# Opening loads of the attention moved into the projection stage, and a graph product in three f16 passes

**Trace summary.** The page is one execution under the profiler, slowest core; times in us unless marked ns, Lnnn a source line. Parts: engine busy times, 40 slices in busy tenths (PEclk is TensorE's granted clock), DMA queues, the critical chain, the costliest instruction groups (busy, mean ns, idle before and its releaser), DMA issues. The chain is left out here.

```text
span 3233.4 us, 47036 instructions
## 1 busy us (share of the span) xinstructions
PE 3075.2 (95%) x17388; PEld 1169.2 (36%) x17388; DVE 2052.4 (63%) x2869; ACT 1424.2 (44%) x979; POOL 1159.3 (36%) x1174
## 2 busy tenths in 40 slices
PE   6988999999999999999897999999999999999996
PEld 2433444444444444444343222222222222222222
DVE  5743333333333333333256999999999999999996
ACT  2322111111111111111245776777777776777773
POOL 3332444444444444444342233333333333323332
PEclk9998999999999999999898999999999999999998
DMA  7766777777777777776323999999999999999997
GB/s 176 200 154 158 184 185 182 186 185 185 186 183 182 183 186 182 181 182 171 103 69 86 190 208 201 215 210 211 214 205 218 203 215 199 212 210 211 214 200 141
DMA packets 496457, 595.40 MB, mean 184 GB/s; under 512 B 362864, under 2 KB 371056, under 8 KB 496304
## 3 DMA queue, kind: packets, MB, share of 16 engines
q0 software_dynamic: 121936, 411.37, 59.1%
q1 hardware_dynamic: 374368, 181.99, 24.1%
HBM read 197.92 MB, written 41.94 MB: 74 GB/s over the span
## 5 line engine op out<-in xcount | busy, mean ns | idle before, releaser
L1264 DVE SCALAR_TENSOR_TENSOR w_w<-mask_tile,w_w 128x1024 f32<-128x1024 int8 x1024 | 1187.3, 1215 | 10.1 <-ACT w_w L1229 8.9
L1229 ACT ACTIVATE w_w<-w_psD,neg_unit 128x2048 f32<-128x2048 f32 x512 | 1007.6, 1968 | 394.1 <-PE w_psD L1346 286.2
L1360 PE MATMUL w_psO<-w_w,feats 128*64 128x512 f32 x4096 | 993.9, 606 | 0.0
L1191 POOL DMA_DIRECT2D w_partial<-w_w x464 | 398.7, 860 | 919.9 <-DVE w_w L1264 772.7
L626 PE MATMUL a_psS<-hT_hi,a_gT 128*128 128x512 f16 x2048 | 620.3, 381 | 29.2 <-DVE a_maxes L693 14.9
L661 ACT ACTIVATE a_scores<-a_scores,a_neg_max 128x4096 f32<-128x4096 f32 x32 | 118.7, 3709 | 814.2 <-DVE a_neg_max L699 814.2
L693 DVE CUSTOM_DVE_ANT_0 a_scores<-a_psS,a_adj,a_row_scale 128x512 f32<-128x512 f32 x256 | 192.0, 750 | 404.2 <-PE a_psS L626 334.4
L588 POOL TENSOR_SCALAR a_flags<-a_strip 128x1024 int8<-128x1024 f32 x128 | 357.7, 2794 | 187.1 <-DMA a_strip<-adjT 184.7
L1360 PEld LDWEIGHTS w_psO<-w_w,feats 128*64 128x64 f32 x4096 | 250.2, 136 | 397.3 <-issue 320.5
L704 DVE SCALAR_TENSOR_TENSOR a_p_lo<-a_scores,a_p_hi 128x1024 f16<-128x1024 f32 x128 | 156.8, 1246 | 370.3 <-ACT a_p_hi L667 370.3
L626 PE MATMUL a_psS<-hT_lo,a_gT 128*128 128x512 f16 x1024 | 390.1, 381 | 0.0
(11 more groups left out here) (180 smaller groups left out, 2071.4 us busy)
## 6 DMA issues: line engine op xcount, KB each, us to landing
w_partial<-w_w POOLq DMA_DIRECT2D x512, 512.0 KB, 6.6
a_strip<-adjT POOLq DMA_DIRECT2D x128, 512.0 KB, 5.4
a_adj<-adj SPq DMA_DIRECT2D x128, 512.0 KB, 4.7
mask_dram<-a_flags POOLq DMA_DIRECT2D x128, 128.0 KB, 2.9
mask_tile<-mask_dram SPq DMA_DIRECT2D x32, 512.0 KB, 7.2
q_xh<-x POOLq DMA_DIRECT2D x32, 256.0 KB, 3.3
g_dram<-q_g_rows POOLq DMA_DIRECT2D x32, 256.0 KB, 4.5
a_x_in<-x POOLq DMA_DIRECT2D x32, 256.0 KB, 3.7
```

The source lines that it names most:

```text
L1191: pool.dma_start(partial[:, q % 2, chain, :, :], w[:, g % WS, DMA_HEADS[0]:GH, :], accum_op=ALU.add).then_inc(dma_added[q % 2][chain], 16)
L1229: act.activation(w[:, slot, :, :], psD[:, :].rearrange("p (a m) -> p a m", a=GH), ACT.Exp, scale=res["neg_unit"][:, :]).then_inc(exped, 1)
L1264: dve.scalar_tensor_tensor(out=w[:, slot, heads, :], in0=mask_tile[:, i, k % MASK_BLOCKS, :].unsqueeze(1).broadcast_to([P, 2, MC]), scalar ...
L1360: mm = pe.matmul(psO[pair][F * i:F * i + F, :], feats[:, k, F * head:F * head + F], w[:, slot, 2 * pair + i, :], start=(k == 0), stop=(k = ...
```

**Timings so far.**

- time, median of 3 runs: 3235.11 us (3233.96 to 3236.62)
- profiled execution, time: 3234.99 us
- profiled execution, span: 3233.4 us
- TensorE busy over the span: 3075.2 us, 95%
- VectorE, ScalarE, GpSimd busy: 63%, 44%, 36%
- mean DMA rate over the span: 184 GB/s
- stretch 150 to 218 us (projection): TensorE busy, DMA share: 67.91 of 68 us, 0.59
- stretch 218 to 232 us (boundary): TensorE busy: 0.96 of 14 us
- stretch 232 to 1540 us (attention): TensorE busy: 1291.88 of 1308 us
- stretch 1598 to 1725 us (graph product): TensorE, VectorE, ScalarE, GpSimd busy: 125.31, 61.55, 55.30, 58.48 of 127 us

**Computes.**

```python
# layer 0
h = relu(layernorm(x))
scores = (h @ W_Q) @ (h @ W_K).T * adj / sqrt(512)
x = x + softmax(scores, axis=1) @ (h @ W_V)
# layer 1, for each of 8 heads
h = relu(layernorm(x))
feats = h @ kernels[head]                      # 512 -> 64
a_s, a_n = feats @ attn_self[head], feats @ attn_neigh[head]
dense = exp(-(a_s[:, None] - a_n[None, :]) ** 2) * (adj > 0)
dense = dense / (dense.sum(axis=1, keepdims=True) + EPS)
out[head] = dense @ feats + biases[head]
x = x + relu(concat(out))
```

**Change tried.** The tiles for adj, the transposed g, and the weights' scale now live through all stages. SyncE issues the attention's opening loads after the h transposes of block 24 of the projection, and TensorE and SyncE no longer wait for `projected` when the attention begins. The layer-1 weights are loaded in the projection into the place of W_V, scaled by their largest entry, split into two f16 parts there, and stored to DRAM. The graph product loads these parts, splits h in the same way (ScalarE computes it twice, VectorE subtracts), transposes both parts on TensorE in f16, and multiplies in three f16 passes. The mask tile and one tile of the aggregation reuse the new lasting tiles.

```diff
 def project_rows(...)          # SyncE
+            def load_for_attention():
+                sp.wait_ge(product, DT)
+                sp.wait_ge(g_high, 4)
+                for part in range(2):
+                    sp.dma_start_transpose(res["gT"][:, 0, part, :].rearrange("p (t n) -> p t n", n=P),
+                                           res["g_dram"][0, :, part, :]).then_inc(res["g_loaded"][0], 16)
+                for q in range(CHUNKS // 2):
+                    cols = slice(2 * q * CHUNK, (2 * q + 2) * CHUNK)
+                    sp.dma_start(res["spare"][:, cols], res["adj"][0:P, cols]).then_inc(res["adj_loaded"][q], 16)
             for t in range(DT):
                 turn_weights(t)
+            sp.dma_start(wv[:, :, :], res["wk1"].rearrange("(t p) n -> p t n", p=P)).then_inc(k_loaded, 16)
             for b in range(BLOCKS):
                 turn_h(b)
+                if b == ATTEND_AT:          # 24
+                    load_for_attention()
+            sp.wait_ge(k_high, DT)
+            sp.wait_ge(k_low, DT)
+            sp.dma_start(res["wk1_dram"], k_parts).then_inc(k_stored, 16)
+            sp.wait_ge(k_stored, 16)
             sp.sem_inc(res["projected"], 1)
...
+            def high_wk1(t):                # ScalarE, steps 18 to 21
+                act.wait_ge(m_low, 1)
+                act.wait_ge(k_step, DT + 5)
+                act.activation(k_parts[:, 0, t, :], wv[:, t, :], ACT.Copy, scale=k_inverse[:, :]).then_inc(k_high, 1)
...
 def attend(...)                # SyncE and TensorE
-            sp.wait_ge(res["projected"], ENGINES)
-                if b:
+                if b and not (isinstance(b.number, int) and b.number == 0):
...
-            pe.wait_ge(res["projected"], ENGINES)
...
 def graph_rows(...)            # ScalarE
+                act.activation(h_rows[:, b % 2, 0, :], xin[:, b % XS, :], ACT.Relu, bias=shift[:, b:b + 1],
+                               scale=rstd[:, b:b + 1]).then_inc(h_high, 1)
...
-                act.activation(hT[:, b % 2, :], psT[b % 2][:, :], ACT.Copy).then_inc(hT_copied, 1)
+                act.activation(hT[:, b % 2, 0, :], psT[b % 2][0][:, :], ACT.Copy).then_inc(hT_high, 1)
...                             # VectorE
+            def low_part(b):
+                dve.wait_ge(h_high, b + 1)
+                dve.tensor_tensor(h_rows[:, b % 2, 1, :], h[:, b % 2, :], h_rows[:, b % 2, 0, :], ALU.subtract
+                                  ).then_inc(h_low, 1)
+
+            def copy_hT(b):
+                dve.wait_ge(hT_ready, b + 1)
+                if b >= 2:
+                    dve.wait_ge(y_ready, b - 1)
+                dve.tensor_copy(hT[:, b % 2, 1, :], psT[b % 2][1][:, :]).then_inc(hT_low, 1)
...
             for b in range(BLOCKS + 1):
+                if b + AHEAD < BLOCKS:
+                    low_part(b + AHEAD)
+                if b + 1 < BLOCKS:
+                    copy_hT(b + 1)
...                             # TensorE
-                for t in range(DT):
-                    mm = pe.transpose(psT[b % 2][:, t * P:(t + 1) * P], h[:, b % 2, t * P:(t + 1) * P], ident[:, :])
+                for part, ready in enumerate((h_high, h_low)):
+                    pe.wait_ge(ready, b + 1)
+                    for t in range(DT):
+                        mm = pe.transpose(psT[b % 2][part][:, t * P:(t + 1) * P],
+                                          h_rows[:, b % 2, part, t * P:(t + 1) * P], ident_half[:, :])
...
-                for t in range(DT):
-                    mm = pe.matmul(psY[b % 2][:, :], hT[:, b % 2, t * P:(t + 1) * P], wk1[:, t, :],
-                                   start=(t == 0), stop=(t == DT - 1))
+                for i, (h_part, w_part) in enumerate(((1, 0), (0, 1), (0, 0))):
+                    for t in range(DT):
+                        mm = pe.matmul(psY[b % 2][:, :], hT[:, b % 2, h_part, t * P:(t + 1) * P], wk1[:, w_part, t, :],
+                                       start=(i == 0 and t == 0), stop=(i == 2 and t == DT - 1))
```

More of the change, by code:

```diff
@@ L128, in project_rows @@
     SPAN = 8
+    ATTEND_AT = 24
     EARLY = AHEAD + SPAN + 1
+    TOP_AT, SPLIT_AT = 10, 18
     STEPS = range(-AHEAD, BLOCKS + LAG + 1)
@@ L132, in project_rows @@
         sb, ps, sem = open_allocator(nc, stack, "q_")
-        wq, wk, wv = sb("wq", [P, DT, D]), sb("wk", [P, DT, D]), sb("wv", [P, DT, D])
+        wv = sb("wv", [P, DT, D])
+        wq, wk = [res["spare"][:, i * DT * D:(i + 1) * DT * D].rearrange("p (t n) -> p t n", n=D) for i in range(2)]
         m = sb("m", [P, DT, D])
@@ L152, in project_rows @@
         warm = sb("warm", [P, 1])
+        k_tops, k_top, k_inverse = sb("k_tops", [P, DT]), sb("k_top", [P, 1]), sb("k_inverse", [P, 1])
+        k_parts = m[:, :, :].rearrange("p t n -> p (t n)").bitcast(F16).rearrange("p (a t n) -> p a t n", a=2, n=D)
         g_top, g_unit, g_inverse = sb("g_top", [P, 2]), sb("g_unit", [P, 2]), sb("g_inverse", [P, 2])
@@ L161, in project_rows @@
         v_turned, warmed = sem("v_turned"), sem("warmed")
+        k_loaded, k_step, k_spread = sem("k_loaded"), sem("k_step"), sem("k_spread")
+        k_high, k_low, k_stored = sem("k_high"), sem("k_low"), sem("k_stored")
         diagonal_ready, spread, unit_ready = sem("diagonal_ready"), sem("spread"), sem("unit_ready")
@@ L295, in _ @@
                     scale_g(s - LAG)
+                if 0 <= s - SPLIT_AT < DT:
+                    high_wk1(s - SPLIT_AT)
                 if s + EARLY < BLOCKS and (s + EARLY) % SPAN == SPAN - 1:
@@ L377, in low_g, with top_of_wk1, diagonal_of_wk1, scale_of_wk1 @@
                                          op0=ALU.mult, op1=ALU.subtract).then_inc(g_low, 1)
+            def top_of_wk1(t):
+                dve.wait_ge(k_loaded, 16)
+                dve.tensor_reduce(k_tops[:, t:t + 1], wv[:, t, :], AX.X, ALU.max, apply_absolute_value=True
+                                  ).then_inc(k_step, 1)
+            def diagonal_of_wk1():
+                dve.wait_ge(k_step, DT)
+                dve.tensor_reduce(k_top[:, :], k_tops[:, :], AX.X, ALU.max).then_inc(k_step, 1)
+                dve.wait_ge(k_step, DT + 1)
+                dve.tensor_scalar(m_diagonal[:, :], ident[:, :], k_top[:, :], None, ALU.mult).then_inc(k_step, 1)
+            def scale_of_wk1():
+                dve.wait_ge(k_spread, 1)
+                dve.tensor_reduce(k_top[:, :], psTop[:, 0:P], AX.X, ALU.max, apply_absolute_value=True
+                                  ).then_inc(k_step, 1)
+                dve.wait_ge(k_step, DT + 3)
+                dve.tensor_scalar(res["wk1_unit"][:, :], k_top[:, :], LEAST, 1.0 / W_TOP, ALU.max, ALU.mult
+                                  ).then_inc(k_step, 1)
+                dve.wait_ge(k_step, DT + 4)
+                dve.reciprocal(k_inverse[:, :], res["wk1_unit"][:, :]).then_inc(k_step, 1)
+            def low_wk1(t):
+                dve.wait_ge(k_high, t + 1)
+                dve.scalar_tensor_tensor(out=k_parts[:, 1, t, :], in0=wv[:, t, :], scalar=k_inverse[:, :],
+                                         in1=k_parts[:, 0, t, :], op0=ALU.mult, op1=ALU.subtract).then_inc(k_low, 1)
             for b in range(2):
@@ L444, in _ @@
                     low_g(s - LAG)
+                if 0 <= s - TOP_AT < DT:
+                    top_of_wk1(s - TOP_AT)
+                if s == TOP_AT + DT:
+                    diagonal_of_wk1()
+                if s == TOP_AT + DT + 2:
+                    scale_of_wk1()
+                if 0 <= s - SPLIT_AT - 1 < DT:
+                    low_wk1(s - SPLIT_AT - 1)
             dve.wait_ge(unit_ready, 1)
@@ L484, in _ @@
                     mm.then_inc(spread, 1)
+                if s == TOP_AT + DT + 1:
+                    pe.wait_ge(k_step, DT + 2)
+                    pe.matmul(psTop[:, 0:P], ones[:, :], m_diagonal[:, :], start=True, stop=True).then_inc(k_spread, 1)
                 if 0 <= s - LAG < BLOCKS:
@@ L503, in attend @@
         sb, ps, sem = open_allocator(nc, stack, "a_")
-        adj = sb("adj", [P, N])
+        adj, gT = res["spare"], res["gT"]
         scores = sb("scores", [P, N])
@@ L507, in attend @@
         pT_lo = sb("pT_lo", [P, N], F16)
-        gT = sb("gT", [P, 2, 2, D], F16)
         row_scale = sb("row_scale", [P, 2])
@@ L527, in attend @@
         x_loaded, x1_stored = sem("x_loaded"), sem("x1_stored")
-        adj_loaded = [sem(f"adj_loaded{q}") for q in range(CHUNKS // 2)]
-        g_loaded = [sem("g_loaded0"), sem("g_loaded1")]
+        adj_loaded, g_loaded = res["adj_loaded"], res["g_loaded"]
         scale_ready = sem("scale_ready")
@@ L737, in graph_rows @@
     XS = 4
+    AHEAD = 2
     with ExitStack() as stack:
         sb, ps, sem = open_allocator(nc, stack, "g_")
-        wk1 = sb("wk1", [P, DT, D])
+        wk1 = sb("wk1", [P, 2, DT, D], F16)
         asn = sb("asn", [P, 2, D])
@@ L743, in graph_rows @@
         h = sb("h", [P, 2, D])
-        hT = sb("hT", [P, 2, D])
+        h_rows = sb("h_rows", [P, 2, 2, D], F16)
+        hT = sb("hT", [P, 2, 2, D], F16)
```

(82 more changed lines are left out.)

**After the run.** Run time went down by 0.65%.

The kernel took 3212.11 us (3210.32 to 3218.53, four runs) against 3234.53 us before (now the median of four runs): ratio 0.9935, 95% interval 0.9917 to 0.9952, or 22.4 us faster. The profiled execution is the longest of the four, 3218.53 us with a span of 3217.0, so its trace shows some 6 us less gain than the median.

The account below looks back on a forecast made before the run. The prediction took TensorE, with its own work and waits, to bound the kernel where the change acts. It summed 13.5 (boundary) + 12 (graph product) - 3.5 (weights' load) - 6 (adj) = 16 us, giving 3219 us, between 3206 and 3231.

Parts of the forecast that it names:

- 12 us from a shorter graph product: Graph product, 32 blocks: a block falls from 3.87 us to 3.5, 32 x 0.37 = 12 us less.
- 4 from the open boundary with its moved loads: Start of the attention and projection: 13.5 us won, less 3.5 for the weights' load and 6 for adj.
- 3.2 us of TensorE work in a block of 128 rows: Graph product: twelve f16 matmuls take about 2.6 us and eight transposes some 0.6 on TensorE.
- The boundary itself: Projection to attention: TensorE's 13.17 us idle shrinks to a stop of about 1; first score block ends about 13.5 earlier.
- The price in the projection: Projection's h transposes: weights ahead of the first cost 3.5 us, adj ahead of later ones about 6.
- Their split, put at nothing: Projection: VectorE and ScalarE have room for splitting the weights; no time was counted for it.
- The rest of the attention follows it: Attention after the first score block: it moves earlier along with that block's gain of about 13.5 us.
- The mechanism behind the wait for h: Projection, SyncE queue: adj's 2 MB, 11 us at 184 GB/s, precede h transposes issued 4.4 us early; one 6 us stall.

**Why the prediction was right, and where it was not.**

The forecast was 3219 us (3206 to 3231) and faster; measured were 3212.11 us and 22.4 us less than before. It had 12 us from a shorter graph product and 4 from the open boundary with its moved loads. The product gained more than that, and the boundary with its loads something between nothing clear and 7 us.

- **The main cause is the graph product.** Its stage shrank by 19.8 us, from 138.36 to 118.53. With the f16 product alone, loads and gates as before, the kernel was 15.1 us faster and the stage took 119.34 us. With the moved loads alone it was 3232.48 us against 3234.15, a ratio of 0.9995 (0.9985 to 1.0004), and the stage took 139.70. Set on top of the f16 product, the moved loads brought 6.9 us more. So the product made 15 to 20 us of the 22.4, and the loads 2 to 7, of which the 2 can't be told from none; why the two orders differ is not shown.
- **The mis-sized term: 12 us for the product.** The forecast counted 3.2 us of TensorE work in a block of 128 rows and added 0.3 because VectorE and ScalarE were nearly as busy. Measured is 3.28 us, which is eight transposes in 0.70 and twelve matmuls in 2.6, with no gap between. VectorE, with its four passes of 0.69 and a copy of 0.42 us, even waited 0.34 us a block. 32 blocks times 0.59 us, the step from 3.87 to 3.28, are 19 us. Engines that are each nearly full did not add up. The kernel has two buffers for each of the tiles that pass between them, so they can work on different blocks; that this is the reason is read from the code, and no run changed it.
- **The boundary itself was right.** The forecast had TensorE's idle time there gone and the first block's scores 13.5 us earlier. TensorE's 13.17 us wait became 1.61, and its first matmuls ran in 0.38 us and not 0.58 (granted clock 1.00 over 229 to 236 us, where it had been 0.50 over 232 to 236). VectorE's maximum of the first score block (256.13 us before, 253.10 after) came 3.0 us earlier although the projection ended 10.7 later: 13.7 us won. With the loads issued behind the last h transpose the kernel took 3204.33 us, 14.7 less than with the f16 product alone, so the gain at the boundary reaches the end.
- **The price in the projection was seen, but a little small.** The forecast had 3.5 us for the weights ahead of the first h transposes and 6 for adj ahead of later ones; in the trace the projection ended 10.7 us later. For the weights' load it shows nothing clear (the first g matmul at 62.27 us against 62.95). Their split, put at nothing because VectorE and ScalarE have room, made TensorE wait 0.76 us for the scale. For adj there is a wait of 7.18 us, with the matmuls behind it at half the clock (0.50 over 182 to 187 us). With the loads behind the last h transpose that wait was gone, the projection ended at 221.59 us and not 229.63, and the kernel took 7.8 us less.
- **"The rest of the attention follows it" did not hold in the two main traces.** The 3.0 us left after the first scores were gone before TensorE resumed block 1's, 1.82 us later than before. In block 0's softmax ScalarE waited 10.45 and 0.83 us for the transposed low parts, where it had waited 4.67 and 2.46. Over all six traces the two waits come to 7.1 to 13.3 us together, and the largest (11.85 and 1.44) were with the loads as before, so this isn't tied to the early loads; what makes it vary is not shown.
- **The mechanism behind the wait for h.** The forecast had the 2 MB of adj go ahead of the h transposes in SyncE's queue and need 11 us. The trace fits: adj took from 169.57 to 181.4 us, and the two h transposes behind it landed within 1.1 us of its end. But the shared queue is not what it takes. With adj in ScalarE's queue the waits were 7.29 and 8.73 us and the kernel took 3221.26 us, and the first of them was for transposes issued before any of adj: the transfers share the DMA engines. The Trainium skill says so in "DMA: Bandwidth & Descriptors", section "Issuing engines are not separate DMA queues": a transfer runs on the same 16 engines whichever engine starts it, and they interleave. The trace of that run agrees, with those h transposes at 8.5 and 11.8 us to landing. How much of the 7.18 us is queue order and how much sharing is not separated.

So the total was met in part by luck: the product brought about 8 us more than forecast, and the projection's price and the first softmax took some of it back. The stages behind the graph product took 1492.4 us before and 1493.6 to 1496.2 in the five traces in which two of their tiles lie in the new lasting ones. With a single trace of before, it is open whether that is spread between executions or a small price of the change.

**What to carry to other kernels.**

An early load was free of a wait here only where the neighbouring transfers had slack: look at how long before its use each of them is issued (here 4.4 us), and put a bulk load behind the last of them, not among them. Changing the issuing queue did not make that room (two waits in place of one). Where one engine's own sum is the longest, even by little, and the others are double-buffered, first count the block at that sum: here it was 3.2 us forecast and 3.28 measured.

**What the runs showed of the hardware.**

A block of the f32 product (eight matmul rows in the trace, with four transposes) took 3.87 us, and twelve f16 matmuls with eight transposes 3.28 us, so three f16 passes are cheaper than one f32 product here. Eight f16 transposes took 0.70 us, four f32 ones 0.60. The same 2 MB landed in 7.0 us a piece (median) from SyncE's queue and in 12.7 us from ScalarE's, and the kernel with the second queue was the slower one, 3221.26 us against 3212.11; that was not expected. h transposes issued just before the load from the other queue landed after 8.5 and 11.8 us, against 4.9 and 4.1 (medians) before.
